# Up routing with its weights stationary, a second room for first tokens, and the first unit's loads placed earlier

### What is the reference?

```python
def _L0_attn_ref(q, W_query, W_key, W_val, W_out):
    norm = 1.0 / np.sqrt(KEY_DIM)
    Q = jnp.einsum('bsd,hdk->hbsk', q, W_query)
    K = jnp.einsum('bsd,hdk->hbsk', q, W_key)
    V = jnp.einsum('bsd,hdv->hbsv', q, W_val)
    attn = jax.nn.softmax(norm * jnp.einsum('hbqk,hbnk->hbqn', Q, K), axis=-1)
    ...
def kmoe(x_flat, W_router, A, B, scale, bias, d_in1, d_in2, d_out1, d_out2, top_k):
    logits = x_flat @ W_router.T          # up: 1024 inputs, 64 experts
    vals, idx = jax.lax.top_k(logits, top_k)
    probs = jax.nn.softmax(vals, axis=-1)
    xs = x_flat.reshape(-1, d_in1, d_in2)
    Y = jnp.einsum('nkoi,nij,nkpj->nkop', A[idx], xs, B[idx])
    out = jnp.einsum('nkop,nk->nop', Y, probs).reshape(-1, d_out1 * d_out2)
    return out * scale + bias

h = gelu(kmoe(x.reshape(-1, 1024), W_up, A_up, B_up, ...))
y = kmoe(h, W_down, A_down, B_down, ...)
```

### Which lines change?

Three things are changed. In the attention the 12 loads of the first unit are issued as 8 behind part 7 and 4 behind part 8 (parts counted from 0; before, 3 behind each of parts 9 to 12), and they wait for the stores of the even parts alone; the loads of the second unit come one behind each part, those of the third after all parts, and the rows of maxima of the first unit go out in two lots of six. In the Kronecker stage the up routing has the router's 64 columns as stationary operand and 512 rows moving, for each half of the output's partitions; a VectorE copy and 4 transposes bring the logits to rows. The picks are made for two blocks first, for the other six after the first one-hots. The first chunk's tokens use two rooms in turn.

```diff
--- before.py
+++ after.py
@@ -102,7 +102,7 @@
     HALF = UNITS // 2
     TOP = 4
     PER = 2 * DT
-    FIRST = 2 * PER + 1
+    FIRST = 2 * PER - 1
     EARLY = NC - LEAD // (2 * PER)
     ROW = H0 * (HD + 1)
     FAR = QT + N // ROW
@@ -162,13 +162,13 @@
                                  src[level, u * HG * HD:(u + 1) * HG * HD, :].rearrange("(h d) t -> d h t", h=HG)
                                  ).then_inc(qk_landed[slot], 16)
 
-            def send_top(u):
+            def send_top(u, pieces=range(12)):
 
                 sp.wait_ge(rows_ready, u + 1)
-                for part in range(3):
+                for piece in pieces:
+                    part, b = piece // 4, piece % 4
                     row = qs[STACK + part:STACK + part + 1, u % SLOTS, :, :].rearrange("o h (q b j) -> o b (h q) j", b=4, j=32)
-                    for b in range(4):
-                        sp.dma_start(row[:, b, :, :], top_rows[b * 32:(b + 1) * 32, part, :]).then_inc(rows_landed, 16)
+                    sp.dma_start(row[:, b, :, :], top_rows[b * 32:(b + 1) * 32, part, :]).then_inc(rows_landed, 16)
 
             def send_parts(c, o):
                 b, n = c * CH // S, c * PER + o
@@ -195,16 +195,18 @@
                     send_parts(c, o)
                     n = c * PER + o
                     if n == FIRST:
-                        wait_kept(2)
-                    if FIRST <= n < FIRST + 4:
-                        load(0, range((n - FIRST) * 3, (n - FIRST + 1) * 3))
-                    if FIRST + 4 <= n < FIRST + 16:
-                        for j in range((n - FIRST - 4) * 2, (n - FIRST - 3) * 2):
-                            load(1 + j // 12, [j % 12])
+                        sp.wait_ge(parts_kept[0], PER * 16)
+                        load(0, range(8))
+                    if n == FIRST + 1:
+                        load(0, range(8, 12))
+                    if FIRST + 3 <= n < FIRST + 15:
+                        load(1, [n - FIRST - 3])
+                    if n == NC * PER - 4:
+                        send_top(0, range(6))
                     if n == NC * PER - 3:
-                        send_top(0)
+                        send_top(0, range(6, 12))
             wait_kept(NC)
-            for u in range(3, SLOTS - 1):
+            for u in range(2, SLOTS - 1):
                 load(u)
             for u in range(UNITS):
                 if u + SLOTS - 1 < UNITS:
@@ -1908,6 +1910,7 @@
         zc = m.sb("zc", [P, TILES, D])
         tb = m.sb("tb_s", [P, BUFS, 2, T.CLASSES, K2, 2, W1])
         y = m.sb("y_s", [P, 2, W1, W1])
+        up_raw = y[:, 0, :, :].rearrange("p t n -> p (t n)")[:, 0:CH]
         best_u = m.sb("best_u", [P, BLOCKS, 8])
         place_u = m.sb("place_u", [P, BLOCKS, 8], U32)
         idx_u = m.sb("idx_u", [P, BLOCKS, K2])
@@ -1924,6 +1927,11 @@
         hot_d = m.sb("hot_d", [P, 2, 2, K2, 2, E])
         xs = hot_d[:, :, :, :, :, :].rearrange("p v r k u e -> p (v r k u e)").rearrange("p (q t n) -> p q t n", q=2, t=4)
         ohd = m.sb("ohd", [P, 2, 2, K2, P])
+        xs_more = ohd[:, :, :, :, :].rearrange("p v r k n -> p (v r k n)").rearrange("p (q t n) -> p q t n", q=2, t=4)
+
+        def part_room(c, part):
+            return xs_more if c == 0 and part % 2 else xs
+
         stats = m.sb("stats_s", [P, TILES, 6])
         total = m.sb("total_s", [P, TILES])
         diff = m.sb("diff_s", [P, TILES])
@@ -1937,12 +1945,14 @@
         pr = m.ps("pr_s", [P, 2, CH])
 
         gathered, kept_act, kept_dve = m.sem("gathered_k"), m.sem("kept_act_k"), m.sem("kept_dve_k")
+        xs_more_landed = m.sem("xs_more_landed_k")
         xs_landed, own_ready, xb_made, h_kept = m.sem("xs_landed_k"), m.sem("own_ready_k"), m.sem("xb_made_k"), m.sem("h_kept_k")
         slot_landed = [m.sem("slot0_landed_k"), m.sem("slot1_landed_k")]
         s1_ready, mid_act, mid_dve, s2_ready, biased, h_ready = (m.sem("s1_ready_k"), m.sem("mid_act_k"), m.sem("mid_dve_k"), m.sem("s2_ready_k"),
                                                          m.sem("biased_k"), m.sem("h_ready_k"))
         up_logits, hot_u_ready, hot_u_turned, ohu_ready = (m.sem("up_logits_k"), m.sem("hot_u_ready_k"),
                                                            m.sem("hot_u_turned_k"), m.sem("ohu_ready_k"))
+        up_kept, up_turned = m.sem("up_kept_k"), m.sem("up_turned_k")
         gap_ready, gate_ready = m.sem("gap_ready_k"), m.sem("gate_ready_k")
         logits_ready, logits_kept, logits_turned = m.sem("logits_ready_k"), m.sem("logits_kept_k"), m.sem("logits_turned_k")
         hot_d_ready, hot_d_turned = m.sem("hot_d_ready_k"), m.sem("hot_d_turned_k")
@@ -1960,17 +1970,21 @@
         @block.sync
         def _(sp):
             def tokens_in(c, part):
-                if part:
+                if c == 0:
+                    if part >= 2:
+                        sp.wait_ge(xb_made, (part - 1) * K2)
+                elif part:
                     sp.wait_ge(xb_made, (c * PARTS + part) * K2)
-                elif c:
+                else:
                     sp.wait_ge(hot_d_turned, 2 * c)
                 for g in range(4):
                     r2 = g // K2
                     rows = slice(c * T.ROWS + r2 * PAIRS, c * T.ROWS + (r2 + 1) * PAIRS)
                     for q in range(2):
                         q4 = part % 2 * 2 + q
-                        sp.dma_start(xs[g * W1:(g + 1) * W1, q, :, :],
-                                     kept_xt[q4 * W1:(q4 + 1) * W1, part // 2, :, rows]).then_inc(xs_landed, 16)
+                        sp.dma_start(part_room(c, part)[g * W1:(g + 1) * W1, q, :, :],
+                                     kept_xt[q4 * W1:(q4 + 1) * W1, part // 2, :, rows]
+                                     ).then_inc(xs_more_landed if c == 0 and part % 2 else xs_landed, 16)
 
             def residual_in(c):
                 for t4 in range(4):
@@ -2010,13 +2024,18 @@
         def _(pool):
             def spread(c):
                 for part in range(PARTS):
-                    pool.wait_ge(xs_landed, 16 * 8 * (c * PARTS + part + 1))
+                    if c == 0 and part % 2:
+                        pool.wait_ge(xs_more_landed, 16 * 8 * (part // 2 + 1))
+                    elif c == 0:
+                        pool.wait_ge(xs_landed, 16 * 8 * (part // 2 + 1))
+                    else:
+                        pool.wait_ge(xs_landed, 16 * 8 * (c * PARTS + part - 1))
                     for k in range(K2):
                         n = (c * PARTS + part) * K2 + k
                         if n:
                             pool.wait_ge(xb_made, n)
                         pool.tensor_scalar(xb[:, :, k * W1 + part * 8:k * W1 + part * 8 + 8],
-                                           xs[:, :, :, :].rearrange("p q t n -> p n (q t)"), own[:, k:k + 1], None,
+                                           part_room(c, part).rearrange("p q t n -> p n (q t)"), own[:, k:k + 1], None,
                                            ALU.mult).then_inc(xb_made, 1)
 
             def keep_hidden(c):
@@ -2048,12 +2067,16 @@
         def _(pe):
             def route_up():
                 pe.wait_ge(landed, 16 * LOADS)
-                for b in range(BLOCKS):
-                    for k in range(4 * DT):
-                        mm = pe.matmul(pr[:, 0, b * E:(b + 1) * E],
-                                       XT[:, k % DT, k // DT, b * P:(b + 1) * P], ru[:, k, :],
+                for k in range(4 * DT):
+                    for half in range(2):
+                        mm = pe.matmul(pr[half * E:(half + 1) * E, 0, :], ru[:, k, :],
+                                       XT[:, k % DT, k // DT, half * CH:(half + 1) * CH],
                                        start=(k == 0), stop=(k == 4 * DT - 1))
                 mm.then_inc(up_logits, 1)
+                pe.wait_ge(up_kept, 1)
+                for n in range(PER_BANK):
+                    mm = pe.transpose(pr[:, 0, n * P:(n + 1) * P], up_raw[:, n * P:(n + 1) * P], ident[:, :])
+                mm.then_inc(up_turned, 1)
 
             def turn_hot_u(c):
                 pe.wait_ge(hot_u_ready, c + 1)
@@ -2268,7 +2291,7 @@
                 if c + 1 < CHUNKS:
                     keep_hot_u(c + 1)
                 act.activation(warm[:, :], eps[:, :], ACT.Sigmoid)
-                act.wait_ge(gap_ready, c + 2)
+                act.wait_ge(gap_ready, c + 3)
                 act.activation(gate_d[:, :, :], gap_d[:, :, :], ACT.Sigmoid).then_inc(gate_ready, 1)
                 act.wait_ge(hot_d_turned, 2 * c + 2)
                 act.copy(ohd[:, 0, :, :, :].rearrange("p r k n -> p (r k n)"), pr[:, 0, :]).then_inc(ohd_plain, 1)
@@ -2288,10 +2311,12 @@
             act.wait_ge(var_ready, 1)
             act.activation(warm[:, :], eps[:, :], ACT.Sigmoid)
             act.wait_ge(gap_ready, 1)
-            act.activation(gate_u[:, :, :], gap_u[:, :, :], ACT.Sigmoid).then_inc(gate_ready, 1)
```

(36 more changed lines are left out.)

### What did one profiled run look like?

How to read it: one execution, slowest core, us unless ns; L and a number is a source line. 1 busy time by engine, 2 the same in 40 slices (tenths; PEclk the granted TensorE clock), 3 DMA queues, 4 the chain that set the end, 5 groups by cost and what they waited for, 6 DMA issues and landing times. The chain is left out here.

```text
span 2569.7 us, 50804 instructions
## 1 busy us (share of the span) xinstructions
PE 2360.7 (92%) x21394; PEld 1435.0 (56%) x21394; DVE 1807.3 (70%) x2926; ACT 1359.0 (53%) x2241; POOL 333.4 (13%) x191
## 2 busy tenths in 40 slices
PE   6999999999999897899999999879978888888887
PEld 3532222222222374577777777756544878878775
DVE  1878888888886184698999989935977254454555
ACT  3467777777777564455445544542323153434343
POOL 4300000000000014000000000002023433242420
PEclk9999999999999998999999999989989799999998
DMA  6533242232400111000000000010013222223220
GB/s 183 146 56 41 26 51 25 35 42 26 50 1 1 32 50 33 0 1 1 1 1 1 1 1 1 1 39 0 1 71 131 63 80 75 79 93 92 94 85 19
DMA packets 84953, 111.03 MB, mean 43 GB/s; under 512 B 19059, under 2 KB 67830, under 8 KB 82166
## 3 DMA queue, kind: packets, MB, share of 16 engines
q1 hardware_dynamic: 84726, 107.79, 17.7%
HBM read 82.19 MB, written 25.17 MB: 42 GB/s over the span
## 5 line engine op out<-in xcount | busy, mean ns | idle before, releaser
L418 DVE TENSOR_REDUCE top<-scores 128x1 f32<-128x1024 f32 x512 | 602.7, 1218 | 120.8 <-PE scores L254 120.7
L401 ACT ACTIVATE XT<-front 128x512 f32<-128x512 f32 x1024 | 552.8, 600 | 155.5 <-PE front L265 142.9
L254 PE MATMUL scores<-ks,qs 96*128 96x512 bf16 x1024 | 342.8, 382 | 17.7 <-DMA ks<-k_parts 12.8
L265 PE MATMUL front<-qs,ks 99*128 99x512 bf16 x1024 | 348.1, 384 | 10.6 <-DMA qs<-top_rows 6.0
L265 PEld LDWEIGHTS front<-qs,ks 99*128 99x128 bf16 x1024 | 97.8, 97 | 326.6 <-ACT XT L401 237.7
L254 PEld LDWEIGHTS scores<-ks,qs 96*128 96x128 bf16 x1024 | 100.3, 98 | 113.2 <-DMA ks<-k_parts 13.2
L1088 DVE SCALAR_TENSOR_TENSOR both<-both,picks,expd 128x1024 f32<-128x1024 f32 x128 | 162.1, 1277 | 0.0
L1008 ACT ACTIVATE act_t<-pw_e 128x1024 f32<-128x1024 f32 x32 | 32.8, 1026 | 234.6 <-PE pw_e L918 234.6
L1081 DVE TENSOR_TENSOR both<-sim 128x1024 f32<-128x1024 f32 x128 | 150.6, 1219 | 0.0
L2018 POOL TENSOR_SCALAR xb<-hot_d,own_k 128x1024 f32<-128x1024 f32 x32 | 121.4, 3795 | 153.0 <-DMA hot_d<-kept_xt 151.5
L979 ACT ACTIVATE expd<-both,shift 128x1024 f32<-128x1024 f32 x128 | 137.8, 1139 | 3.5 <-DVE both L1081 3.1
(11 more groups left out here) (314 smaller groups left out, 3999.3 us busy)
## 6 DMA issues: line engine op xcount, KB each, us to landing
qs<-q_parts SPq DMA_DIRECT2D x96, 128.0 KB, 5.7
ks<-k_parts SPq DMA_DIRECT2D x96, 128.0 KB, 6.2
expert_slot<-in_b_up SPq DMA_DIRECT2D x4, 2048.0 KB, 8.8
expert_slot<-in_a_up SPq DMA_DIRECT2D x4, 2048.0 KB, 10.5
hot_d<-kept_xt SPq DMA_DIRECT2D x128, 64.0 KB, 2.1
expert_slot<-in_route_down SPq DMA_DIRECT2D x4, 2048.0 KB, 12.0
q_parts<-spare SPq DMA_DIRECT2D x16, 384.0 KB, 3.0
k_parts<-spare SPq DMA_DIRECT2D x16, 384.0 KB, 3.1
```

The source lines that it names most:

```text
L254: mm = pe.matmul(scores[:, slot, half * CH:(half + 1) * CH], qs[0:STACK, u % SLOTS, h, q * P:(q + 1) * P], ks[0:STACK, u % SLOTS, h, half ...
L265: pe.matmul(scores_t[:, n % BANKS, :], ks[0:ROWS, u % SLOTS, h, kb * P:(kb + 1) * P], qs[0:ROWS, u % SLOTS, h, qh * CH:(qh + 1) * CH], sta ...
L401: act.activation(probs[:, t % DEPTH, h, :], scores_t[:, n % BANKS, :], ACT.Exp, scale=float(HD) ** -0.5).then_inc(probs_ready, 1)
L418: dve.tensor_reduce(top[:, n % TOPS:n % TOPS + 1], scores[:, slot, :], AX.X, ALU.max).then_inc(job_read, 1)
```

### What were the times without the change?

| | before |
|---|---|
| median of 3 runs | 2572.57 us |
| profiled execution, its own time | 2571.63 us |
| its span in the trace | 2569.7 us |
| PE busy | 2360.7 us (92%) |
| DVE busy | 1807.3 us (70%) |
| ACT busy | 1359.0 us (53%) |
| POOL busy | 333.4 us (13%) |
| mean granted TensorE clock | 0.965 |

### What was expected?

The prediction took the attention's start and the Kronecker up routing to lie on the path that sets the end, as stages follow one another. Sum: 2572.6 - 8 - 15 = 2549 us, range 2538 to 2560 us.

### Faster or slower?

Run time went down by 0.82%.

The changed kernel takes 2548.78 us (median of 4 runs, 2547.66 to 2553.8) against 2572.2 us (median of 4, 2563.98 to 2573.71) before: ratio 0.9918, 95% interval 0.9896 to 0.9939. The gain is 0.8%: clear of the noise, but so small that by a margin of 2% the two kernels would count as equally fast.

What follows compares the result with a forecast made beforehand.

Steps and rivals of the forecast that it cites:

- Loads 5.8 us earlier: Attention's start: the first unit's loads, issued from 44.73 us before, can start about 5.8 us earlier, in one dense lot.
- Net 8 us at the attention's start: Attention's start: net gain of 8 us from earlier loads, against a 12.76 us TensorE wait, after allowing for delayed stores.
- the loads would be in at about 52 us: Attention's start: the first unit's loads, on which TensorE had waited until 62.62 us, would have landed at about 52 us.
- this cost: Attention's start: stores of parts 8 and 9 queue behind the loads and ScalarE waits for them; no separate size given.
- The halves overlap: Kronecker up routing: the two halves should overlap; no overlap was the strongest way to no gain, about 2573 us (same: 0.08).
- The routing at 12 us: Kronecker up routing: 32 records take 15 us at half clock, say 12 us if the clock rises, instead of 27.56 us.
- Copy and transposes 2.3 us: Kronecker stage, after the up routing: the added copy, transposes and their handovers cost about 2.3 us.
- Picking two blocks first gives 2 us back: Kronecker stage, picks after the routing: picking two blocks instead of eight gives about 2 us back.
- the 15 us forecast: Kronecker stage: net gain of 15 us from the shorter routing, less copy and transposes, plus the shorter picks.
- GpSimd takes nothing back with two rooms: Kronecker stage, first chunk's tokens: with two rooms GpSimd ends before the shortened gather does, so it costs 0 us.
- the 2029 us forecast: Kronecker stage: GpSimd's last part, which ended at 2044.85 us before, would end near 2029 us with two rooms.

### Why was the prediction right, and which of its steps missed?

The main cause of the gain is the up routing at the start of the Kronecker stage, whose 64 router columns are now the stationary operand while 512 rows stream past them, in two halves that alternate. Before, it held TensorE for 27.56 us; after, for 9.26 us. From its start to the first gather matmul the time fell from 34.43 to 17.85 us, by 16.6 us. Two things shorten the routing. The halves run at the same time: with the halves put one after the other it took 14.33 us. And the granted clock, which stood at 0.50 through all 27.56 us of the old form, rose 4.2 us after the start of the new one. Without both there would be no gain: at half clock, with the halves in turn, the records started 0.85 us apart, which makes 27.3 us for all 32 (an estimate). So at an unchanged clock fewer weight loads alone buy nothing. Whether they are what let the clock rise, no run shows.

The second cause is the earlier start of the first unit's loads in the attention: its main loop starts at 131.15 instead of 138.96 us, 7.8 us earlier, and the routing, some 1850 us behind that in both kernels, starts 8.4 us earlier. The other placements in the attention (rows of maxima in two lots, the second unit's loads more spread out) were not tested apart from it.

Changed alone, the Kronecker stage gave 10 us (2560.3 against 2570.2 us, 6 to 14 by the interval) and the attention 7 us (2563.17 against 2570.2 us, 3 to 11). That is 17 us of the 23 us of the whole change; the intervals leave room for the rest, but no run shows where it lies.

The prediction was 2549 us; measured were 2548.78 us. Both gains came from the stretches that it named; that it hit within 0.2 us is luck. Three kernels with the same code up to the routing start it at 1975.9, 1976.9 and 1980.7 us, and terms of the sum that were off by 1 to 3 us cancel. It gave 0.90 to "faster": the interval of the ratio, 0.9896 to 0.9939, lies clear of 1, but a forecast of 0.9% could not have passed a margin of 2%.

- Loads 5.8 us earlier: right. They start at 38.08 us instead of 44.73 us; 0.77 us of the difference was there before the change acts, since the store of part 4 was issued at 29.67 us instead of 30.44 us.
- Net 8 us at the attention's start: right in size, 7.8 us by the start of the main loop, of which 0.8 us was there before the change acts, but by another path than said. The two kernels with the old attention start the main loop at 138.96 and 139.97 us, four with the changed one at 130.68 to 132.29 us. The step that failed is that the loads would be in at about 52 us and let the first scores run. They were in at 54.3 us, and TensorE then was not waiting for them: the stores of parts 8 and 9 took 9.0 us behind the loads instead of 3.0 us, ScalarE waited 7.23 us for one, and the first scores came only at 57.94 us, 4.7 us earlier than before. The prediction named this cost, but not its size. The rest came after: TensorE needed 68.82 - 62.62 = 6.2 us from the first scores to the next ones before, most of it at half clock, and 62.39 - 57.94 = 4.45 us after; and the wait of the main loop's first matmul for the rows of maxima fell from 4.0 to 2.3 us. With three loads behind each part instead of lots of eight and four, the stores landed in 3.1 us, but the scores then waited 4.31 us for loads and the main loop started at the same 131.2 us.
- The halves overlap: right. With the halves one after the other the routing took 14.33 us instead of 9.26 us. "TensorE: Matmul & The Clock Gate" in the Trainium skill, section on packing small matmuls, says that matmuls smaller than the array can run at the same time, each at its own tile position, whose column follows from the partition where the output starts. The trace agrees for two halves of 64 columns, by the 5.1 us that the order alone is worth.
- The routing at 12 us: 2.7 us too long. The clock had risen 4.2 us after its start (0.50 until 1984.9 us, 0.98 from there to 1990 us), earlier than the 12 us allow, and a record of 512 columns took 0.43 us at full clock, not the 0.47 us of the sum, which had been read off a group of four with the end of the last one in it. The old form, 128 records of 64 columns with a weight load each, never got the full clock: 0.50 for all of 27.56 us.
- Copy and transposes 2.3 us: they took 1.5 us (1989.96 to 1991.50 us). Picking two blocks first gives 2 us back: it gave 2.1 us (3.4 us before, 1.3 us after).
- What the sum lacked: the one-hots of VectorE took 3.9 us instead of 1.7 us, because single instructions of them took up to 1.89 us beside GpSimd's spread, which before happened to be waiting for its tokens at that moment. That took back 2.2 us. So 18.3 - 1.5 + 2.1 - 2.2 = 16.7 us stand against the 15 us forecast, for which the sum had 15.6 - 2.3 + 2 (27.56 us less 12 us are 15.6 us).
- GpSimd takes nothing back with two rooms: right. Its spread ended at 2020.03 us, 8.5 us before the gather and 9 us sooner than the 2029 us forecast: the pauses between its parts fell from 5.2 to 6.5 us each to 0.17 us, and it also began 8.4 us earlier. With one room TensorE waited 9.63 us for it, and `up` started 8.6 us later after the routing's start.
- The sum is met also by a cancellation. The two gains in the trace are 8.4 + 16.6 = 25.0 us, and the span fell by 22.2 us: 2.8 us were lost behind the first gather. The last chunk's down stage lost 3.4 us, where TensorE's idle time put down to nothing that the profile shows rose from 0.3 to 2.5 us. That is within what the same code swings: with only the attention changed, the untouched stretch from the gather's start to the end took 553.6 us against 546.2 us. What sets these idle spots was not tested.

### What carries over to other kernels?

Make the operand with few columns the stationary one and stream the long one, when few columns of results are wanted: it lets two column halves run together if they alternate, and here the clock rose with it, which the old form never saw. At half clock and without the alternation the new form would have taken as long as the old one (27.3 us by the estimate above, against 27.56 us). Shorten a stage only together with whatever runs beside it: with one room for the tokens GpSimd took back 8.6 of the 16.6 us. When loads are moved forward in a queue, look at who waits for the stores behind them; here a wait of 12.76 us for loads became one of 7.23 us for a store. And look at where a traced run stands among its runs before reading a difference of a few us from it: here one trace was of the fastest of ten runs and one of the slowest.

### What did the runs show of the hardware?

TensorE's granted clock stayed at 0.50 (the lower of its two levels, 1.2 GHz) for 27 us of unbroken records of 64 columns, each with its weight load. With records of 512 columns on the same data it rose about 4 us after the start, to 2.4 GHz, both with the halves alternating and with the halves in turn. It was so in all seven traces, two of the old form and five of the new. What in the two streams makes the difference was not separated.

Single instructions of VectorE took far more than their usual time beside GpSimd's tensor_scalar. The timeline of VectorE in the changed kernel:

```profile
1992.82 0.26 DVE L2357 TENSOR_SCALAR hot_u<-iota_s,idx_u 128x64 f32<-128x64 f32 x1
1993.00 1.89 DVE L2358 TENSOR_SCALAR hot_u<-iota_s,idx_u,gate_u 128x64 f32<-128x64 f32 x1
...
1995.58 1.09 DVE L2357 TENSOR_SCALAR hot_u<-iota_s,idx_u 128x64 f32<-128x64 f32 x1
...
1996.88 1.93 DVE L2342 TENSOR_TENSOR gap_u<-best_u 128x6 f32<-128x6 f32 x1
```

The same two lines in the kernel before, where GpSimd was waiting for tokens:

```profile
2020.04 0.25 DVE L2315 TENSOR_SCALAR hot_u<-iota_s,idx_u 128x64 f32<-128x64 f32 x1
2020.20 0.31 DVE L2316 TENSOR_SCALAR hot_u<-iota_s,idx_u,gate_u 128x64 f32<-128x64 f32 x1
```

The one-hots (lines 2357 and 2358) usually take 0.24 to 0.31 us. Every kernel with the short routing shows single ones of 1.89 to 1.99 us, and neither kernel with the old routing goes above 0.31 us. One pair of traces separates it further. With one room for the tokens GpSimd stopped at 1991.71 us, and the same subtraction of 6 elements that took 1.93 us above, beside a running GpSimd, took 0.17 us while GpSimd waited:

```profile
1991.97 0.17 DVE L2334 TENSOR_TENSOR gap_u<-best_u 128x6 f32<-128x6 f32 x1
```

"SBUF — State Buffer" in the Trainium skill, section on the two sides of SBUF, says that VectorE, in a two-port mode or with two inputs in SBUF, and GpSimd take a shared pair of ports as an exclusive lock, and that the one that comes second is blocked for the whole of the other's instruction. The traces agree that the two block each other, but not on how long, and there the measurement decides. GpSimd's two instructions of the first part (minimum, median and maximum ns, first and last start):

```profile
L2037 POOL TENSOR_SCALAR xb<-hot_d,own_k x2: 3739/3749/3759, 1989.0 to 1992.9; 128x1024 f32<-128x1024 f32 x2
```

The second ran for 3.76 us from 1992.9 us on, yet the blocked one-hot ended at 1994.89 us, 2.0 us into it, and the next four ran at their usual length. The 1.93 us subtraction ended at 1998.81 us, again 2.0 us into the GpSimd instruction that had started at 1996.79 us. The two stretched one-hots from 1995.58 us on ended at 1996.7 us, together with GpSimd's instruction. So VectorE was held for parts of each instruction and not for the whole of it. Why those parts is not shown.
